# Four stages behind attention run sample by sample, the last mix joined to the experts, and idle products on TensorE

**Profiler page.** One profiled execution on the slowest core, in us unless ns is written; L12 is line 12 of the kernel. 1 busy time (PEld: TensorE's weight loads), 2 busy tenths in 40 slices (PEclk: granted clock), 3 DMA queues, 4 the chain that ended last, 5 costly groups with the idle time before them and its releaser, 6 DMA issues. The chain is left out here.

```text
span 701.1 us, 12206 instructions
## 1 busy us (share of the span) xinstructions
PE 574.3 (82%) x4294; PEld 469.3 (67%) x4294; DVE 383.4 (55%) x960; ACT 299.5 (43%) x855; POOL 69.8 (10%) x90
## 2 busy tenths in 40 slices
PE   6497997387989989897566877969998999999935
PEld 5386786253666666664365654559987999999934
DVE  2117636658899999986257452435652333333315
ACT  1123432243566566654157775735563222222211
POOL 5682000001000000000000000000000000000004
PEclk9799898665999999999577779968999999999986
DMA  9300000000000000000090003300005999999412
GB/s 320 94 0 2 1 0 1 0 0 1 1 2 2 0 0 0 2 1 1 7 332 0 1 0 93 110 0 1 3 1 216 377 313 322 315 320 284 69 40 91
DMA packets 19656, 58.25 MB, mean 83 GB/s; under 512 B 2627, under 2 KB 9397, under 8 KB 19478
## 3 DMA queue, kind: packets, MB, share of 16 engines
q1 hardware_dynamic: 13366, 47.84, 19.4%
q0 software_dynamic: 1056, 4.73, 3.8%
q10 hardware_dynamic: 5184, 5.02, 2.3%
HBM read 52.86 MB, written 4.72 MB: 82 GB/s over the span
## 5 line engine op out<-in xcount | busy, mean ns | idle before, releaser
L1930 DVE SCALAR_TENSOR_TENSOR ex_act_t<-banks,b_sb,ex_gelu 128x128 f32<-128x128 f32 x128 | 36.1, 345 | 95.6 <-ACT ex_gelu L1913 95.6
L1913 ACT ACTIVATE ex_gelu<-banks,b_sb 128x128 f32<-128x128 f32 x128 | 36.6, 369 | 100.7 <-PE banks L1887 100.7
L1882 PE MATMUL banks<-slots_t,w 128*128 128x128 f32 x512 | 62.5, 275 | 1.0 <-PEq L1606 1.0
L1882 PEld LDWEIGHTS banks<-slots_t,w 128*128 128x128 f32 x512 | 61.2, 192 | 1.4 <-issue 1.3
L1074 DVE TENSOR_REDUCE att_max<-banks 128x4 f32<-128x1024 f32 x48 | 58.6, 1221 | 2.2 <-PE banks L736 1.3
L924 ACT ACTIVATE att_prob<-banks 128x1024 f32<-128x1024 f32 x48 | 49.1, 1023 | 16.6 <-PE banks L759 16.6
L1900 PE MATMUL banks<-w,ex_act_t 128*128 128x192 f32 x256 | 50.2, 339 | 0.6 <-DVE ex_act_t L1930 0.6
L1900 PEld LDWEIGHTS banks<-w,ex_act_t 128*128 128x128 f32 x256 | 40.7, 189 | 4.6 <-DVE ex_act_t L1930 0.9
L1887 PE MATMUL banks<-slots_t,w 64*128 64x128 f32 x512 | 37.2, 285 | 0.0
L736 PE MATMUL banks<-k_t,q_t 96*128 96x256 bf16 x192 | 31.0, 287 | 4.3 <-DVE att_max L1074 4.1
L774 PE MATMUL banks<-att_prob,val 128*32 128x256 f32 x384 | 28.6, 419 | 7.0 <-ACT att_prob L924 6.8
(11 more groups left out here) (231 smaller groups left out, 1171.1 us busy)
## 6 DMA issues: line engine op xcount, KB each, us to landing
w<-in_w SPq DMA_DIRECT2D x32, 768.0 KB, 7.4
w<-in_w2e SPq DMA_DIRECT2D x32, 384.0 KB, 8.1
w_slot<-in_w_slot SPq DMA_DIRECT2D x8, 576.0 KB, 4.5
rows_scratch<-ex_rows ACTq DMA_DIRECT2D x32, 96.0 KB, 6.4
yn_all<-rows_scratch POOLq DMA_DIRECT2D x8, 384.0 KB, 7.2
out<-co_final SPq DMA_DIRECT2D x8, 192.0 KB, 1.9
wk_t<-in_wk_t ACTq DMA_DIRECT2D x1, 579.0 KB, 5.1
wq_t<-in_wq_t SPq DMA_DIRECT2D x1, 579.0 KB, 5.5
```

What stands on the lines that cost most here:

```text
L1882: nc.tensor.matmul(bank[:, j * P:(j + 1) * P], g.w1[e][:, first + j * P:first + (j + 1) * P], x[:, 0, :], start=(j == 0), stop=False, skip ...
L1913: nc.scalar.activation(gelu[n % 2][:, j * P:(j + 1) * P], gate_bank(n)[:, j * P:(j + 1) * P], ACT.Gelu_apprx_tanh, bias=g.t["b1"][:, n, HB ...
L1930: nc.vector.scalar_tensor_tensor(out=act_t[n % 2][:, j * P:(j + 1) * P], in0=value_bank(n)[:, j * P:(j + 1) * P], scalar=g.t["b1"][:, n, j ...
```

**Old kernel.**

| | us |
|---|---|
| median of 3 runs | 701.97 |
| lowest and highest | 698.33, 703.11 |
| the profiled execution | 702.88 |
| its span, first to last instruction | 701.1 |
| TensorE busy in the span | 574.3 |
| VectorE, ScalarE, GpSimd busy | 383.4, 299.5, 69.8 |
| mean granted TensorE clock | 0.883 |

**Reference program.**

```python
h = _L0_tok_ref(x, ...)
h = h + _L0_attn_ref(_layernorm(h, axis=-1), ...)
h = h + _L0_ffn_ref(_layernorm(h, axis=-1), ...)
...
xn = _l2norm(x) * scale * gamma_in
xg = xn.reshape(b, G, g, d)
phi = _l2norm(slots1) * scale
logits1 = jnp.einsum('bGgd,esd->bGges', xg, phi)
disp1 = jax.nn.softmax(logits1, axis=2)
comb1 = jax.nn.softmax(logits1.reshape(b, G, g, E1 * S1), -1)
slots = jnp.einsum('bGgd,bGges->bGesd', xg, disp1)
yn = _l2norm(slots) * scale * gamma2[None, None, :, None, :]
means = yn.reshape(b, G, E1, m, ns, d).mean(axis=4)
se2 = jnp.einsum('bGkmd,kdf->bGkmf', means, w_slot2)
se2 = _l2norm(se2.reshape(b, G, E1, m, E2, d).transpose(0, 1, 2, 4, 3, 5)) * scale
logits2 = jnp.einsum('bGksd,bGkemd->bGksem', yn, se2)
disp2 = jax.nn.softmax(logits2, axis=3)
comb2 = jax.nn.softmax(logits2.reshape(b, G, E1, S1, E2 * m), -1)
slots2 = jnp.einsum('bGksd,bGksem->bGkemd', yn, disp2)
u = jnp.einsum('bGkemd,kedh->bGkemh', slots2, w1) + b1
v, gate = jnp.split(u, 2, axis=-1)
o = jnp.einsum('bGkemh,kehd->bGkemd', v * jax.nn.gelu(gate), w2) + b2
out2 = jnp.einsum('bGkpd,bGksp->bGksd', o.reshape(b, G, E1, E2 * m, d), comb2)
out = jnp.einsum('bGPd,bGgP->bGgd', out2.reshape(b, G, E1 * S1, d), comb1)
```

**Patch.**

`first_slots` is unrolled into steps in which different samples are in different phases; GpSimd makes `x` and scales `comb`. Features are laid out as 128 and 64, and two remainders of 64 share one tile of 128 rows. `x` has columns of 1e-3 beside it, so that one square also brings in the epsilon term. `second_slots` takes the means where they lie and has three weight buffers in place of two. `second_dispatch` puts two uses in one PSUM bank and orders the halves of its products in pairs. `combine` is gone: `experts` mixes the bias of each sample into PSUM, then the rows, and the last four experts' rows move directly to their place. `keep_busy` multiplies the identity with itself into a bank that nobody reads; it stands ahead of waits at the end of the token mixer, in attention's start and end and in `first_slots`. The diff, cut:

```diff
+def keep_busy(nc, g, bank, count):
+
+    for _ in range(count):
+        nc.tensor.matmul(g.ps[bank][:, 0:P], g.ident[:, :], g.ident[:, :], start=True, stop=True)
...
                 if more:
                     turn(i + 1, ahead=True)
+                else:
+                    keep_busy(nc, g, 1, 8)
                 norm_stats_pe(pe, i, 1)
+                if not more:
+                    keep_busy(nc, g, 1, 9)
...
             def prologue():
+                keep_busy(nc, g, 0, 14)
                 turn_x(0)
                 for t in range(TPS):
                     make_qk(0, 0, t)
@@ -719,6 +733,7 @@
                 for t in range(TPS):
                     make_qk(1, 1, t, FRONT_1)
                 make_v(0, 0, 1)
+                keep_busy(nc, g, 0, 10)
                 for quad in range(QUADS):
                     fill_quad(0, quad)
...
                 mix(n, s, QUADS - 1)
+                keep_busy(nc, g, 0, 3)
                 turn_out(n)
+                keep_busy(nc, g, 0, 3)
                 turn_mixed(n)
+                keep_busy(nc, g, 0, 3)
                 project(n)
+                keep_busy(nc, g, 0, 6)
...
+            def logits(n):
+                pe.wait_ge(S["kept"], n + 1)
+                if n >= 2:
+                    pe.wait_ge(S["comb_exped"], TPS * (n - 1))
+                for part in range(2):
+                    for to_slots in (True, False):
                         for t in range(TPS):
+                            rows, c = chunks(t)[part]
+                            of_x, of_phi = x_t[n % 2][rows, c, :], g.phi_t[rows, c, :]
+                            lhs, rhs = (of_phi, of_x) if to_slots else (of_x, of_phi)
+                            first = 0 if to_slots else P
+                            last = nc.tensor.matmul(g.ps[LOGITS(n)[t]][:, first:first + P], lhs, rhs,
+                                                    start=(part == 0 and to_slots), stop=(part == 1),
+                                                    skip_group_check=True)
+                last.then_inc(S["logits"], 1)
...
+            def make_slots(n):
+                pe.wait_ge(S["disp_kept"], n + 1)
+                pe.wait_ge(S["slots_normed"], GPS * n)
+                for t in range(TPS):
+                    for half in range(2):
+                        rows = slice(GROUP * half, GROUP * (half + 1))
+                        last = nc.tensor.matmul(g.ps[SLOTS[half]][:, AND_ONE(t)], disp[n % 2][rows, t, :],
+                                                x[n % NX][rows, AND_ONE(t)], start=True, stop=True)
+                last.then_inc(S["slots_made"], 1)
...
+            keep_busy(nc, g, 6, 12)
+            pe.wait_ge(S["ones_set"], 2 * NX)
+            turn(0)
+            keep_busy(nc, g, 6, 3)
+            for n in range(BATCH + 4):
+                if 0 <= n - 1 < BATCH:
+                    turn_disp(n - 1)
+                if n < BATCH:
+                    logits(n)
+                if n + 1 < BATCH:
+                    turn(n + 1)
+                if 0 <= n - 3 < BATCH:
+                    turn_means(n - 3)
+                if 0 <= n - 1 < BATCH:
+                    turn_comb(n - 1)
+                if 0 <= n - 1 < BATCH:
+                    make_slots(n - 1)
+                if 0 <= n - 2 < BATCH:
+                    make_means(n - 2)
...
+            for n in range(BATCH + 4):
+                if 0 <= n - 2 < BATCH:
+                    squares(n - 2)
+                    root_slots(n - 2)
+                if 0 <= n - 3 < BATCH:
+                    keep_mean_rows(n - 3)
+                if n + 1 < BATCH:
+                    keep(n + 1)
+                if n < BATCH:
+                    disp_exp(n)
+                    comb_exp(n)
+                if n in (1, 3):
+                    root(2 + n // 2)
...
+            for n in range(2):
+                row_stats(n)
+            make_x(0)
+            for n in range(2, 4):
+                row_stats(n)
+            for n in range(BATCH + 4):
+                if 0 <= n - 1 < BATCH:
+                    keep_disp(n - 1)
+                if n < BATCH:
+                    maxima(n)
+                if 0 <= n - 2 < BATCH:
+                    norm_slots(n - 2)
+                if 0 <= n - 1 < BATCH:
+                    keep_comb(n - 1)
+                if 0 <= n - 3 < BATCH:
+                    keep_means(n - 3)
+                if n < BATCH:
+                    invert(n)
+                if n + 4 < BATCH:
+                    row_stats(n + 4)
...
+            def make_x(n):
+                pool.wait_ge(S["rooted"], n // 2 + 1)
+                if n >= 3:
+                    pool.wait_ge(S["weighted"], n - 1)
+                for t in range(TPS):
+                    col = n * TPS + t
+                    nc.gpsimd.tensor_scalar(centred[n % 2][:, t, :], g.h[:, col, :], mv[:, col, 0:1],
+                                            factor[:, col:col + 1], ALU.subtract, ALU.mult
+                                            ).then_inc(S["centred"], 1)
+                pool.wait_ge(S["centred"], TPS * n)
+                if n >= NX:
+                    pool.wait_ge(S["slots_made"], n - NX + 1)
+                nc.gpsimd.tensor_tensor(x[n % NX][:, 1:1 + TPS * DIM].rearrange("p (t d) -> p t d", t=TPS),
+                                        centred[n % 2][:, :, :],
+                                        g.t["gamma_in"].unsqueeze(1).broadcast_to((P, TPS, DIM)), ALU.mult
+                                        ).then_inc(S["weighted"], 1)
+
+            def scale_comb(n):
+                pool.wait_ge(S["inverted"], n + 1)
+                nc.gpsimd.tensor_tensor(comb[n % NC][:, :, :], comb[n % NC][:, :, :],
+                                        comb_inv[:, n, :].unsqueeze(2).broadcast_to((P, TPS, P)), ALU.mult
+                                        ).then_inc(S["combined"], 1)
+
+            for s in range(NX):
+                for col in (0, TPS * (DIM + 1) - 1):
+                    nc.gpsimd.memset(x[s][:, col:col + 1], 1e-3).then_inc(S["ones_set"], 1)
+            for n in range(1, 3):
+                if n == 1:
+                    pool.wait_ge(S["weighted"], 1)
+                make_x(n)
+            for n in range(BATCH):
+                scale_comb(n)
+                if n + 3 < BATCH:
+                    make_x(n + 3)
...
+                means = g.means_t[:, :, k, :, :].rearrange("p c g m -> p c (g m)")
                 for b in range(2):
-                    for c in range(2):
-                        last = nc.tensor.matmul(g.ps[4 * s + b][:, 0:2 * DIM], mean_k[s][:, c, :],
-                                                weight[s][:, c, b * 2 * DIM:(b + 1) * 2 * DIM],
-                                                start=(c == 0), stop=(c == 1))
-                last.then_inc(S["made"][s], 1)
-
-            def turn(i, s):
-                pe.wait_ge(S["normed"][s], i + 1)
-                pe.wait_ge(S["kept_v"][s], i)
-                pe.wait_ge(S["kept_s"][s], i)
+                    nc.tensor.matmul(g.ps[MADE(k) + b][:, 0:COLS], means[:, 0, :], weight[:, b * COLS:(b + 1) * COLS],
+                                     start=True, stop=False)
+                for b, part in ((0, slice(0, REST)), (1, slice(REST, P))):
+                    last = nc.tensor.matmul(g.ps[MADE(k) + b][:, 0:COLS], means[part, 1, :],
+                                            weight[part, 2 * COLS:3 * COLS], start=False, stop=True)
+                last.then_inc(S["made"], 1)
...
+                flat = g.yn[:, n * GPS:(n + 1) * GPS, :].rearrange("p g d -> p (g d)")
+                for q in range(PAIRS):
+                    for c in range(3):
+                        first = (3 * q + c) * P
+                        last = nc.tensor.transpose(g.ps[TURN[q]][:, c * P:(c + 1) * P], flat[:, first:first + P],
+                                                   g.ident[:, :])
...
+                for q in range(PAIRS):
+                    for odd in range(2):
+                        nc.tensor.matmul(g.ps[LOGITS[odd]][:, q * P:(q + 1) * P], yn_t[n % W][:, q, 2 * odd, :],
+                                         g.se2_t[:, 2 * odd, n * PAIRS + q, :], start=(q == 0), stop=False,
+                                         skip_group_check=True)
+                for q in range(PAIRS):
+                    for odd, part in ((0, slice(0, REST)), (1, slice(REST, P))):
+                        last = nc.tensor.matmul(g.ps[LOGITS[odd]][:, q * P:(q + 1) * P], yn_t[n % W][part, q, 1, :],
+                                                g.se2_t[part, 1, n * PAIRS + q, :], start=False, stop=True,
+                                                skip_group_check=True)
...
+                pe.wait_ge(S["disp_kept"], n)
                 for gr in range(GPS):
-                    last = nc.tensor.transpose(g.ps[TURNED][:, gr * P:(gr + 1) * P], logits[n % W][:, gr, :],
```

(154 more changed lines are left out.)

599 lines of the change are left out of this document (204 added, 395 removed).

**Estimate beforehand.** The prediction took the kernel as bound by a row of stages behind attention, each waiting for the one before, so stage savings count fully. 12 + 5 + 5 + 12 + 4 = 38 us off gave 664 us, range 648 to 684.

**Effect.** Faster: a run takes 5.4% less time than it did.

The changed kernel took 662.39 us (median of 4 runs, 662.09 to 665.32), against 700.70 us for the kernel before, timed beside it (4 runs, 698.33 to 703.11). The ratio is 0.9463, with a 95% interval of 0.9417 to 0.9508: faster by 5.4%, or 38.3 us. The profiled execution took 665.32 us with a span of 663.4 us; it is the slowest of the four, the spans of the other three are 660.1 to 660.5 us.

What follows compares the result with a forecast made beforehand.

Steps and rivals of the forecast that it cites:

- the end: After the last expert's rows: rows go straight to place, bias mixed during the wait; ends 15 us after them, 12 us off.
- First slots: Stage run sample by sample, ScalarE setting the pace at about 6 us a sample: 64 us in place of 76, 12 off.
- The idle products: At attention's start, clock 0.56, and at attention's end: idle products should raise the clock, 4 us off.
- Second slots: Stage of 37.0 us: half the 384-column products go as pairs of 64 rows, copies ahead of them gone; 5 us off.
- Second dispatch: Stage of 70.0 us: fewer turns and paired halves take about 1 us off per sample, shared bank returns part; 5 off.
- the strongest way to fail: GpSimd slows first slots and added products block ready attention work: 40 us more, 704 us; slower by over 1%: 0.02.

**Why the prediction was right, and where its terms weren't.**

Forecast were 664 us with a range of 648 to 684; measured 662.39 us. That it gets faster, and by about how much, was right; that the total came within 2 us was luck. Of its five terms only the end was right to half a microsecond. Three were too large by 1 to 3 us each and one was less than half of what it should be, and these errors cancel.

**The main cause.** The kernel is 38 us faster mainly since three stretches in which TensorE waited, or ran at a low clock, became shorter; they are 31.3 of the 37.7 us between the two traces. From the last rows to the end it takes 14.9 us where it took 27.2. The last experts' rows no longer pass through memory, and the bias is mixed during the wait for them: without the one the end took 21.1 us, without the other 22.4. First slots takes 64.5 us where it took 74.3; this piece rests on the traces, and no run took it apart. Attention's start is 9.2 us shorter because products of the identity, read by nobody, keep the clock up: put alone into the kernel before they took it from 701.79 to 692.78 us, and without them the changed kernel took 673.88 us and not 662.39.

**The idle products: forecast 4 us, measured 9.** This is the term that was mis-sized. I took the clock of the worst stretch, 0.56, but only 4 us off for all of attention. In the 52.5 us from 130 us on TensorE was busy 37.4 us, at a clock of 0.64. With the products nearly the same work ends by 173 us at 0.92, and the first product with the probabilities starts 8.7 us earlier. Some of the products stand at the token mixer's end, which I hadn't counted. The other half of this term, at attention's end, is small: from the first product with the probabilities to first slots both kernels take about 175 us. Without the idle products of attention's end and of first slots' start the kernel took 665.75 us, but its trace ties only 0.6 us to them, in attention's last 11 us. There the chain is short products between waits for ScalarE and VectorE. The Trainium skill, page "TensorE: Matmul & The Clock Gate", section "What's actually happening", says of the gate that it is set "based on how busy the PE has been recently". The traces agree: 0.64 without the products and 0.92 with them, over nearly the same work.

**First slots: forecast 12 us, measured 9.8, and for another reason.** The new length was right, 64.5 us for a forecast of 64; part of the miss is that I took the stage before as 76 us, where it took 74.3. But the step to that length was wrong. I had ScalarE set the pace at about 6 us a sample. The period is 5.86 us, near by luck, and ScalarE doesn't set it. The window of three periods in the changed kernel:

```profile
366.40:384.00 17.60, 13.62 (x123) 9.70 (x123) 11.77 (x41) 12.27 (x63) 7.83 (x9) 1.00 0.01 1
```

ScalarE is busy 12.27 of 17.60 us, 4.1 us a sample, TensorE 13.62, VectorE 11.77. What repeats is a ring of waits between two engines, in which each waits for the other once a sample. TensorE's timeline of the changed kernel over one sample:

```profile
372.31 0.93 PE L1304 MATMUL banks<-fs_x,fs_disp 64*128 64x193 f32 x8 [0.57 <-DVE yn_all L1456]
373.49 0.53 PE L1313 MATMUL banks<-yn_all,average 128*32 128x192 f32 x8 [0.25 <-DVE means_t L1464]
373.95 0.44 PE L1294 MATMUL banks<-ident,fs_disp_t 128*128 128x128 f32 x2
374.22 0.61 PE L1276 MATMUL banks<-fs_x_t,phi_t 128*128 128x128 f32 x4
...
375.53 0.39 PE L1276 MATMUL banks<-phi_t,fs_x_t 64*128 64x128 f32 x4
...
378.17 0.93 PE L1304 MATMUL banks<-fs_x,fs_disp 64*128 64x193 f32 x8 [0.74 <-DVE yn_all L1456]
```

and of all engines, VectorE's lines in the same sample:

```profile
375.97 0.42 DVE L1432 TENSOR_REDUCE fs_neg_slot<-banks 128x4 f32<-128x256 f32 x1 [1.12 <-PE banks L1276]
376.31 0.41 DVE L1434 TENSOR_REDUCE fs_neg_tok<-banks 128x2 f32<-128x256 f32 x1
376.64 1.38 DVE L1456 SCALAR_TENSOR_TENSOR yn_all<-banks,fs_slot_fac,gamma_sb 128x192 f32<-128x192 f32 x4
```

Slots and means, the turn, the logits until 375.9 us, then the maxima and the scaling on VectorE until 378.0 us, and the next slots at 378.17 us. Each link waits for the one before, and no engine is full. With the scaling put ahead of the maxima the period fell to 5.47 us and first slots to 63.3, but the kernel took 666.29 us and wasn't faster. In that run the scaling waited 0.72 us a sample for its factor from ScalarE, whose exponentials in turn waited for the maxima. So ScalarE's list is part of a second ring, only 0.4 us a sample below the first.

That the stage is shorter because samples overlap rests on the period: 5.86 us a sample, where the second four samples took 34.2 us (389.0 to 423.2 us), 8.6 each. My forecast read them as 36.0 us, in a window that reaches 1.8 us into second slots. This was read, not isolated by a run. A rival stands beside it: the lists also became shorter, ScalarE's busy time in the stage fell from 50.2 to 33.7 us and TensorE's from 50.9 to 46.7, in part since copies went and work moved to GpSimd, and no run separates that from the overlap. That it isn't the clock of its start is shown: at half clock there, first slots took 62.6 us.

**Second slots: forecast 5 us, measured 2.3.** The products did shrink. The lines by form of the changed kernel:

```profile
L1595 PE MATMUL banks<-w_slot,means_t 128*128 128x384 f32 x32 | 13.3, 542 | 1.3 <-PEq L1205 1.3
...
L1607 PE MATMUL banks<-ident,ss_se 128*128 128x128 f32 x64 | 9.6, 297 | 3.9 <-DVE se_t L1655 3.9
...
L1598 PE MATMUL banks<-w_slot,means_t 64*128 64x384 f32 x32 | 7.3, 535 | 0.0
...
L1655 DVE COPY se_t<-banks 128x256 f32<-128x256 f32 x16 | 6.8, 425 | 5.0 <-PE banks L1607 4.8
L1655 DVE COPY se_t<-banks 64x256 f32<-64x256 f32 x16 | 6.7, 422 | 0.5
```

The two groups with `w_slot` take 20.6 us together, where they took 24.0, and the pairs of 64 rows have 7.3 us for as many records as the others have in 13.3, 1.8 times as fast. The Trainium skill, page "TensorEngine Tiling (Array Packing)", section "Theoretical Speedup", gives up to 2 times for a dimension of at most 64; the trace agrees. What I left out is what the layout costs: the turned results now go out in four copies per matrix, all on VectorE, 13.5 us together, where it was one on VectorE and one on ScalarE, 5.5 and 4.6 us together. VectorE is busy 21.2 us in the stage where it was 13.8, and TensorE waits 3.9 us for these copies. This reading wasn't tested by a run. Nor is 2.3 us firm: in three of the other traces the same stage took 35.8 to 35.9 us, at a clock of 0.83 and not 0.90.

**Second dispatch: forecast 5 us, measured 3.8.** TensorE's busy time fell by 5.4 us, from 64.7 to 59.3, and the stage gave back the rest in waits. That the shared bank is one of them, as I said, wasn't tested. The size is uncertain too: in the trace of the kernel with its last rows by way of memory the same stage took 65.9 us and not 68.7, at a clock of 0.92 and not 0.88, and by that trace the gain is 6.6 us.

**The end: forecast 12 us, measured 12.3.** The 15 us behind the last rows are 14.9. The parts weren't as simple as I told them. With the bias mixed behind the wait, this stretch took 22.4 us, and with the last rows by way of memory 21.1. Each saving is part work or wait and part clock: 5.4 and 2.1 us for the bias, 3.7 and 2.5 us for the rows. Together these are 13.7 us, more than the 12.3 measured. If the clock's part is lost only once when both are missing, that would account for it; no run left out both.

**The other side.** I had named as the strongest way to fail that GpSimd becomes the slow link of first slots and that idle products stand in front of ready work in attention. Neither came: GpSimd is busy 7.83 of 17.60 us in the window above, and attention's last 11 us became 0.6 us shorter with the products there, not longer.

**What to carry to other kernels.**

Where TensorE waits between short bursts, read the granted clock of the stretch that follows, and cost the stretch at that clock; products that nobody reads gained 9 us ahead of a stretch in which TensorE was busy 37.4 of 52.5 us, and 0.6 us where short products alternate with waits for other engines. Real work that can be moved into a wait paid twice here, for itself and for the clock of the work behind it. When a schedule is unrolled by sample, find the ring of waits in one period before naming an engine as the limit, and look for the next ring before counting what breaking the first will give. Count the copies that a denser layout adds.

**What I hadn't expected of the hardware.**

- The loss of clock isn't the same in every execution: without the idle products of attention's start three runs took 673.8 to 674.7 us and one 665.3, with mean clocks of 0.903 and 0.920. The Trainium skill, page "TensorE: Matmul & The Clock Gate", section "What's actually happening", calls the number of slow products run-variable, for a kernel's start; no run here shows where in the kernel these four executions differ.
- Unedited stages came at two clocks from trace to trace: second slots took 34.5 to 34.6 us at 0.89 to 0.90 or 35.8 to 35.9 us at 0.83, second dispatch 68.7 us at 0.88 or 65.9 us at 0.92.
- An idle stretch ahead of a burst is paid in the burst: the same 64 records took 5.42 us behind 1.66 us of idle time, 7.91 us behind 5.35, and, as bias products, 7.57 us behind 7.14.
- The direct move of one expert's rows in four transfers of 24 KB landed 5.3 to 5.6 us after issue (median), where the store of a 192 KB result took 1.9 us.
